# Mixing the rows of a graph by float32 products of 64x64x64 in the convolution layer and in the layer over eigenvectors

## What was changed

Both mixes call `mix_graphs`, which was there before, on the float32 rows themselves with 64x64 matrices held twice, in partitions 0 to 63 and 64 to 127. The rows' high and low parts are not made any more, and neither are those of the matrices. The way back of the last layer becomes four float32 products of 64x64x512 per group, at the four places of the array, from an operand that is not split. The results of the mix are laid out by graph in PSUM and copied by one ACT and one DVE instruction per group into high and low. In the convolution the operand `ax` has two buffers, the mix of g+1 is placed between the first and the second chunk of the hidden product of g, DVE does 2 pivot steps per group there instead of 6 and the others in the two following stages (1 and 2 per group), and the masks `perm` and `hot` are made during the groups instead of after them.

```diff
# convolution, GpSimd and ScalarE
-                p.tensor_tensor(ys[g % 2][1][:, :, :], rows(hT, g), ys[g % 2][0][:, :, :].bitcast(F32), ALU.subtract).then_inc(yl, 1)
...
-            nc.scalar.activation(ys[g % 2][0][:, :, :], rows(hT, g), ACT.Copy).then_inc(yh, 1)
...
+            def mixed_hi(g):
+                act.wait_ge(mix, g + 1)
+                if g == 1:
+                    act.wait_ge(lstm["hidden"], DONE)
+                a.activation(ax_by_graph[g % 2][0], by_graph(ps_mixed), ACT.Copy).then_inc(axh, 1)
             act.wait_ge(par_in, 32)
+            mixed_hi(0)
             for g in range(GROUPS):
...
+                hidden(g, 0)
+                if g + 1 < GROUPS:
+                    mixed_hi(g + 1)
+                if g and g + 2 < GROUPS:
+                    n1.scale(a, act, rows(hT, g + 2), g + 2)
+                hidden(g, 1)
...
# convolution, VectorE
+            def mixed_lo(g):
+                dve.wait_ge(axh, g + 1)
+                hi, lo = ax_by_graph[g % 2]
+                v.tensor_tensor(lo, by_graph(ps_mixed), hi.bitcast(F32), ALU.subtract).then_inc(axl, 1)
...
+            mixed_lo(0)
+            rows_in(2)
             for g in range(GROUPS):
...
+                if g + 1 < GROUPS:
+                    mixed_lo(g + 1)
+                if g and g + 3 < GROUPS:
                     rows_in(g + 3)
                 if g == 3:
-                    pivots = Seq(dve, c["vector_chain"])
                     ev.begin(v, pivots)
                 if g >= 3:
-                    for j in range(6 * (g - 3), min(6 * (g - 2), N - 1)):
-                        ev.step(v, pivots, j)
+                    pivot_steps(2)
...
# convolution, TensorE
+            def mix_group(g):
+                pe.wait_ge(n1.out, g + 1)
+                for ch in range(C):
+                    i = mix_graphs(t, ps_mixed, rows(hT, g), (A[0:N, 0:N], A[N:P, N:P]), ch)
+                i.then_inc(mix, 1)
+
+            def project(g, k):
+                f = slice(k * P, (k + 1) * P)
+                hi, lo = ax[g % 2]
+                if g:
+                    pe.wait_ge(hid, (g - 1) * HC + k + 1)
+                if k == 0:
+                    pe.wait_ge(axl, g + 1)
+                for ch in range(C):
+                    i = product(t, ps_hid[:, k], (w1s[0][:, ch, f], w1s[1][:, ch, f]), (hi[:, ch], lo[:, ch]), ch == 0, ch == C - 1)
+                i.then_inc(proj, 1)
+            pe.wait_ge(mat_done, 1)
             pe.wait_ge(READ, READS - 1)
+            mix_group(0)
+            transposes(2)
...
             for g in range(GROUPS):
-                y_hi, y_lo = ys[g % 2]
-                pe.wait_ge(yl, g + 1)
-                for ch in range(C):
-                    f = slice(ch * P, (ch + 1) * P)
-                    for r in range(TILES):
-                        i = product(t, ps_mix[:, ch, r * P:(r + 1) * P], (y_hi[:, r, f], y_lo[:, r, f]), (A[0][:, :], A[1][:, :]), True, True)
-                    i.then_inc(mix, 1)
...
+                project(g, 0)
+                if g + 1 < GROUPS:
+                    mix_group(g + 1)
+                if g and g + 3 < GROUPS:
                     transposes(g + 3)
...
+                for k in range(1, HC):
+                    project(g, k)
# last layer, ScalarE
-            a.activation(rows_of[g % 2][0], tiles_of(g), ACT.Copy).then_inc(xh, 1)
...
-                        a.activation(os_[g % 2][0], ps_p2[:, :, :], ACT.Copy).then_inc(oh, 1)
+                        a.activation(os_[g % 2], ps_p2[:, :, :], ACT.Copy).then_inc(od, 1)
# last layer, GpSimd and VectorE
-                p.tensor_tensor(rows_of[g % 2][1], tiles_of(g), rows_of[g % 2][0].bitcast(F32), ALU.subtract).then_inc(xl, 1)
...
-                        v.tensor_tensor(os_[g % 2][1], ps_p2[:, :, :], os_[g % 2][0].bitcast(F32), ALU.subtract).then_inc(ol, 1)
# last layer, TensorE
-                    for r in range(0, TILES, 2):
+                    for b in range(2):
                         if g == LAST:
-                            pe.wait_ge(ol_half, r // 2 + 1)
-                        i = product(t, ps_b[:, r:r + 2, :], (UT[0][:, :], UT[1][:, :]),
-                                    (o_hi[:, r:r + 2, :], o_lo[:, r:r + 2, :]), True, True)
+                            pe.wait_ge(od_half, b + 1)
+                        for half in range(2):
+                            k = slice(half * N, (half + 1) * N)
+                            i = t.matmul(ps_b[b * N:(b + 1) * N, 2 * half:2 * half + 2, :], UT[k, :], os_[g % 2][k, 2 * b:2 * b + 2, :],
+                                         start=True, stop=True, tile_position=(half * N, b * N))
                     i.then_inc(back, 1)
...
                 if 0 in stages:
-                    pe.wait_ge(xl, it + 1)
+                    pe.wait_ge(na.out, it + 1)
                     if it == 0:
-                        pe.wait_ge(u_lo, 4)
-                    mix_tiles(t, ps_mix, rows_of[it % 2], U).then_inc(mix, 1)
+                        pe.wait_ge(u_copied, 2)
+                    for ch in range(C):
+                        i = mix_graphs(t, ps_y[0], tiles_of(it), (U[0:N], U[N:P]), ch, BACK_ORDER)
+                    i.then_inc(mix, 1)
```

More of the change, by code:

```diff
@@ L537, in mix_graphs, with by_graph @@
     return i
+def by_graph(ps):
+    return ps.rearrange("p b c r n -> p b (c r) n")
 def edge_indices(ctx, nc):
@@ L558, in two @@
             return tuple(ctx.enter_context(nc.sbuf_tensor(name + h, shape, F32R)) for h in ("_hi", "_lo"))
-        self.all = two("wo", [P, C, D]), two("sw1", [P, C, P]), two("sw2", [P, D]), two("U", [P, P]), two("UT", [P, P])
+        self.all = two("wo", [P, C, D]), two("sw1", [P, C, P]), two("sw2", [P, D])
+        self.bases = tuple(ctx.enter_context(nc.sbuf_tensor(name, [P, 2 * P], F32)) for name in ("U", "UT"))
 class ScoreBuffers:
@@ L576, in two @@
             return tuple(ctx.enter_context(nc.sbuf_tensor(name + h, shape, F32R)) for h in ("_hi", "_lo"))
-        self.wa, self.norm, self.A = two("wa", [P, C * HID]), RowNorm(nc, ctx, sem, "n1", chain), two("ahat", [P, P])
+        self.wa, self.norm, self.A = two("wa", [P, C * HID]), RowNorm(nc, ctx, sem, "n1", chain), ctx.enter_context(
+            nc.sbuf_tensor("ahat", [P, P], F32))
+        ctx.enter_context(nc.sbuf_tensor("ahat_room", [P, P], F32))
 QUARTS = 4
@@ L606, in convolution_and_projections @@
             o_s = [part_c.enter_context(nc.sbuf_tensor(f"oS{u}", [P, C, GROUP], F32)) for u in range(2)]
-        ax = [sb(f"ax1{n}", [P, C, GROUP], F32R) for n in range(2)]
+        ax = [[sb(f"ax1{n}", [P, C, GROUP], F32R) for n in range(2)]]
         w2s = tuple(sb("w2" + h, [P, HC, D], F32R) for h in ("_hi", "_lo"))
@@ L616, in convolution_and_projections @@
             xt = [[part_c.enter_context(nc.sbuf_tensor(f"x2t{u}{n}", [P, C, GROUP], F32R)) for n in range(2)] for u in range(2)]
[L617 to L620, removed]
+        perm = sb("e_perm", [P, EC, E], F32R)
+        hot, both = (sb(n, [P, EC, 2, N], F32R) for n in ("e_hot", "e_both"))
+        sb("e_room2", [P, 1024])
         w1s, wqv = (tuple(z.rearrange(p, **{k: C}) for z in (wa[0][:, :], wa[1][:, :])) for p, k in (
@@ L624, in convolution_and_projections @@
         stats1, stats2 = sb("bn1_stats", [P, HC, GROUPS, 6]), sb("bn2_stats", [P, C, GROUPS, 6])
-        count, by_node, prod, runs = sb("e_count", [P, E]), sb("e_by_node", [P, E]), sb("e_prod", [N, E]), sb("e_runs", [P, E])
+        count = sb("e_count", [P, E])
+        with ExitStack() as part_a:
+            ax.append([part_a.enter_context(nc.sbuf_tensor(f"ax1b{n}", [P, C, GROUP], F32R)) for n in range(2)])
+        by_node, prod, runs = sb("e_by_node", [P, E]), sb("e_prod", [N, E]), sb("e_runs", [P, E])
+        ax_by_graph = [[z[:, :, :].rearrange("p c (r b n) -> p b (c r) n", r=TILES, b=2) for z in pair] for pair in ax]
         ps_tr = ctx.enter_context(nc.psum_tensor("c_tr", [P, TILES, D], F32))
-        ps_mix = ctx.enter_context(nc.psum_tensor("c_mix", [P, C, GROUP], F32))
+        ps_mixed = ctx.enter_context(nc.psum_tensor("c_mix", [P, 2, C, TILES, N], F32))
+        ps_mix = ps_mixed[:, :, :, :, :].rearrange("p b c r n -> p b (c r n)")
         ps_hid = ctx.enter_context(nc.psum_tensor("c_hid", [P, HC, GROUP], F32))
@@ L634, in convolution_and_projections @@
         w_in, par_in, e_in, set_, w_hi, w_lo = (sem("c_" + n) for n in ("w_in", "par_in", "edges_in", "set", "w_hi", "w_lo"))
-        degree, root, scaled, rowed, mat_done, mat_hi, mat_lo = (sem("gm_" + n) for n in (
-            "degree", "root", "scaled", "row", "matrix", "hi", "lo"))
+        degree, root, scaled, rowed, mat_done = (sem("gm_" + n) for n in (
+            "degree", "root", "scaled", "row", "matrix"))
         res_in, stored = ([sem(f"c1_{n}{u}") for u in range(SEMS)] for n in ("res_in", "stored"))
-        tr, yh, yl, mix, axh, axl, proj, hid, bn = (sem("c1_" + n) for n in (
-            "transposed", "y_hi", "y_lo", "mix", "ax_hi", "ax_lo", "project", "hidden", "bn"))
```

(108 more changed lines are left out.)

85 lines of the change are left out of this document (16 added, 69 removed).

## What the kernel has to compute

```python
# layer 1: features [128, 64, 256]
A_norm = A + jnp.eye(n)
deg = jnp.sum(A_norm, axis=0) + jnp.sum(A_norm, axis=1) - jnp.diagonal(A_norm)
A_hat = A_norm * rsqrt(deg)[:, None] * rsqrt(deg)[None, :]
agg = jnp.einsum('nm,bmd->bnd', A_hat, features)          # mixes the 64 rows of each graph
x = agg.reshape(-1, d)
h = relu(batchnorm(x @ W1.T + b1, g1, be1))               # 512 wide
out = batchnorm(h @ W2.T + b2, g2, be2)
# layer 3
_, U = jnp.linalg.eigh(L_norm)
agg = jnp.einsum('mn,bnd->bmd', U.T, features)            # mixes the rows
h = relu(agg @ W1 + b1)                                   # 128 wide
out = h @ W2 + b2
return jnp.einsum('nm,bmd->bnd', U, out)                  # mixes them back
# after every layer
x = _layernorm(x + layer(x))
```

## Where the time went without the edit

| what | value |
|---|---|
| time, median of 3 runs | 1951.66 us |
| the profiled execution's own time, and its span | 1943.91 us, 1942.1 us |
| busy: PE, DVE, ACT, POOL | 1854.8, 1489.5, 1132.8, 653.3 us |
| convolution, mix and hidden products | about 1108.7 to 1265 us |
| last layer | about 1801.5 to 1942 us |
| ScalarE's high part of a group's rows (L812, L2421) | 1.05 us |
| GpSimd's low part of a group's rows (L745, L2371) | 2.4 us |
| high and low of a mixed group, last layer (ACT L2441, DVE L2518) | 1.03, 1.22 us |
| high and low of a mixed half group, convolution (ACT L843, DVE L989) | 0.60, 0.69 us |
| low part on the way back (DVE L2532) | 1.21 us |
| one pivot step on DVE, start to start (L369, L370) | 0.50 us |
| eight transposes of a group (PE L515) | 1.06 us |

### Its profile

How to read it: one execution, slowest core, us unless ns; L and a number is a source line. 1 busy time by engine, 2 the same in 40 slices (tenths; PEclk the granted TensorE clock), 3 DMA queues, 4 the chain that set the end, 5 groups by cost and what they waited for, 6 DMA issues and landing times. The chain is left out here.

```text
span 1942.1 us, 33381 instructions
## 1 busy us (share of the span) xinstructions
PE 1854.8 (96%) x12153; PEld 1546.0 (80%) x12153; DVE 1489.5 (77%) x3949; ACT 1132.8 (58%) x1776; POOL 653.3 (34%) x1672
## 2 busy tenths in 40 slices
PE   7999999999999999999999999999799999799996
PEld 6777878888899999988877788867699434579896
DVE  7888865666676777788888899868565688889675
ACT  5555564544544545544444467667575798557676
POOL 3444422223233450000000076466443000108775
PEclk9999999999999999999999999999899999899999
DMA  4011010001000000100000043122221000014022
GB/s 136 23 34 66 1 45 1 1 1 44 1 2 1 2 1 1 44 1 1 1 1 1 26 154 109 44 66 89 74 71 61 1 1 1 11 34 132 30 70 88
DMA packets 61680, 71.33 MB, mean 37 GB/s; under 512 B 3782, under 2 KB 55244, under 8 KB 61516
## 3 DMA queue, kind: packets, MB, share of 16 engines
q1 hardware_dynamic: 61516, 69.20, 10.9%
HBM read 44.03 MB, written 25.17 MB: 36 GB/s over the span
## 5 line engine op out<-in xcount | busy, mean ns | idle before, releaser
L2046 ACT ACTIVATE l_gates<-l_acc,l_b 128x512 f32<-128x512 f32 (+1 forms) x408 | 239.9, 620 | 84.4 <-PE l_acc L480 82.6
L478 PE MATMUL l_acc<-l_x_hi,l_w1x_hi 128*128 128x336 f32 (+1 forms) x544 | 188.6, 347 | 1.1 <-ACT l_gates L2046 0.8
L480 PE MATMUL l_acc<-l_x_lo,l_w1x_hi 128*128 128x336 f32 (+1 forms) x544 | 187.6, 345 | 0.0
L479 PE MATMUL l_acc<-l_x_hi,l_w1x_lo 128*128 128x336 f32 (+1 forms) x544 | 187.4, 345 | 0.0
L478 PE MATMUL l_acc<-l_x_hi,l_w0x_hi 128*128 128x512 f32 x464 | 181.7, 392 | 3.3 <-ACT l_gates L2046 3.3
L1935 ACT ACTIVATE l_x_hi<-hT 128x512 fp32r<-128x512 f32 (+1 forms) x112 | 82.4, 786 | 173.6 <-PE l_acc L480 173.6
L480 PE MATMUL l_acc<-l_x_lo,l_w0x_hi 128*128 128x512 f32 x464 | 180.8, 390 | 0.0
L479 PE MATMUL l_acc<-l_x_hi,l_w0x_lo 128*128 128x512 f32 x464 | 180.8, 390 | 0.0
L2056 ACT ACTIVATE l_gates<-l_cell 128x512 f32<-128x512 f32 (+1 forms) x112 | 63.6, 568 | 169.8 <-DVE l_cell L2107 140.2
L249 POOL TENSOR_TENSOR bi_shifted<-bi_shifted 32x126 f32<-32x126 f32 (+61 forms) x62 | 18.0, 290 | 390.7 <-DVE bi_shifted L236 390.7
L1282 ACT ACTIVATE leaky<-sc_g 128x1024 f32<-128x1024 f32 x128 | 121.2, 1032 | 17.2 <-PE sc_g L1403 16.8
(11 more groups left out here) (511 smaller groups left out, 5886.2 us busy)
## 6 DMA issues: line engine op xcount, KB each, us to landing
xin<-in_x_t SPq DMA_DIRECT2D x16, 512.0 KB, 3.7
hidB<-in_x SPq DMA_DIRECT2D x16, 512.0 KB, 4.7
x<-hT SPq DMA_DIRECT2D x16, 512.0 KB, 3.1
hidB<-x SPq DMA_DIRECT2D x16, 512.0 KB, 3.8
x<-hidB SPq DMA_DIRECT2D x16, 512.0 KB, 2.9
attention_residual<-x SPq DMA_DIRECT2D x16, 512.0 KB, 3.9
out_x<-hT SPq DMA_DIRECT2D x16, 512.0 KB, 2.9
l_rawx<-in_wih SPq DMA_DIRECT2D x4, 1024.0 KB, 6.4
```

The costliest lines, as they stand in the source:

```text
L478: t.matmul(out, left[0], right[0], start=start, stop=False)
L479: t.matmul(out, left[1], right[0], start=False, stop=False)
L480: return t.matmul(out, left[0], right[1], start=False, stop=stop)
L2046: i = a.activation(gates[:, j, q, 0:n], acc[:, j, q, 0:n], FUNC[q], bias=b[:, o:o + 1])
```

## On the chip

The kernel now needs 3.1% less time.

The changed kernel takes 1890.1 us (median of four runs, 1889.65 to 1891.92) against 1951.5 us before: a ratio of 0.969, 95% interval 0.967 to 0.971, 61 us less. The profiler traced one execution of each kernel.

What follows compares the result with a forecast made beforehand. TensorE was taken to bound both changed stages. Gains of 24 less about 4 us in the convolution, 30 plus about 2 in the last layer, and 2 back for pivot steps made 50 us, so 1902 us, between 1888 and 1918.

Steps and rivals of the forecast that it cites:

- the start of the convolution: Sum term: about 4 us off the convolution's 24 us gain, for DVE still at the LSTM and for the edge ranks.
- the price of the new products: Both layers: float32 mix 1.16 us a group, last layer's way back 1.05 us, from the same products elsewhere in the kernel.
- period of 9.6 us for the convolution before: Steady convolution of the kernel before: about 12.5 groups in the 120 us window, 9.6 us each.
- 9.6 us of DVE with six pivot steps: Convolution: DVE's time for a group with six pivot steps, from which 2.0 and 0.2 us were taken to reach 7.4.
- the way to a slower kernel: Mix copies exposed with one PSUM buffer: +0.75 us a convolution group, +0.35 last layer, about 1970 us; slower 0.02.
- 7.4 of about 7.9 us: Changed convolution: DVE needs 7.4 us of a group, TensorE's period is about 7.9 us; called close.
- convolution, steady groups: Sum term: 16 groups at 1.5 us less TensorE time each, 24 us gained.
- the two stages that took the pivot steps: Sum term: 37 pivot steps moved into the next two stages, which TensorE bounds, cost 2 us.
- last layer with its ends: Sum terms: 16 groups at 1.9 us, 30 us gained, plus about 2 us at its two ends, where a split falls out.
- the base: The starting time from which the summed 50 us was taken to reach 1902 us; the prediction does not state it.

## Review

### Why the prediction was right, and where its sum was off

The forecast was 1902 us, between 1888 and 1918, and the kernel took 1890.1 us, near the lower edge. The mechanism was the forecast's: cheaper products on the engine that sets the pace. One term of its sum, the start of the convolution, was wrong.

**The main cause.** In both layers TensorE's matmuls set the pace, and the mix by three fp32r products of 128x128x128 was replaced by float32 products of 64x64x64 that run at four places of the array: 24 matmuls at 0.11 us each gave way to 32 products at 0.03 us each. A group's mix fell from 2.64 to 1.16 us and the way back of the last layer from 1.44 to 1.04 us. The period of a group fell from 9.28 to 7.71 us in the convolution and from 7.63 to 5.71 us in the last layer, with TensorE busy for 90 of 90 and 60 of 60 us of steady work afterwards. With the last layer changed alone the kernel took 1916.7 us, with both 1890.1: 35 us for the last layer and 27 for the convolution. With the convolution's new mix issued twice it took 1906.3 us, so TensorE's time there is the kernel's time. The Trainium skill, FP8 and Floating Point Precision, section TensorE Precision Notes, says that true FP32 makes four passes through the array; the old mix had three fp32r matmuls. The Trainium skill, TensorEngine Tiling (Array Packing), section Key Properties, says that different tiles can execute weight loads and matmuls in parallel. In the changed kernel's trace the fp32r products of 512 columns in the hidden layer follow each other after 0.234 us, 0.46 ns a column. By these two statements of the Trainium skill and this row an estimate for a float32 product of 64 columns at one of four places is 4 x 64 x 0.46 / 4 = 29 ns; the trace agrees, with 29 ns for one behind another.

**Right: the price of the new products.** They were priced by the same products elsewhere in the kernel, 1.16 us and 1.05 us a group; measured 1.16 and 1.04 (1.09 as the mean of all 16 groups). A group's period fell by 1.57 and 1.92 us, against a forecast of 1.5 and 1.9. The forecast's period of 9.6 us for the convolution before was too long, as it came from a window with slow groups of the start in it; steady it was 9.28. Its 9.6 us of DVE with six pivot steps has no row behind it either: DVE is busy for 8.8 of the steady 9.28.

**Right, and tested: what else the change had to bring.** The forecast took the copies of the mixed rows as hidden and gave their exposure as the way to a slower kernel. They are hidden because the mix stands one group ahead. With the same float32 mix and its joined copies put ahead of its own hidden products, TensorE waited 1.47 us in each group for DVE, the period was 9.42 us, and the kernel took 1923.0 us: the convolution's gain was gone. (The forecast had priced the copies, if all of them stood open, at 0.75 us a group more than before; at the old place, where the transposes covered part of them, it was 0.14.) Whether copies in halves would have saved the old place was not run. The Trainium skill, TensorEngine Tiling (Array Packing), section PSUM Bottleneck, warns that the copy out of PSUM may become the bottleneck once TensorE is four times faster. At the old place TensorE did wait for such a copy, though it was the delay of one copy and not an engine full of them. The moved place alone could not have given the gain either: TensorE was busy for 74.2 of 74.2 us in eight steady groups before. With the new mix issued twice at the new place, which holds TensorE for 2.02 us, the period was 8.65 us, and an estimate from it for the old mix's 2.64 us is 9.3 us, the period of before. DVE was forecast at 7.4 of about 7.9 us; it is at 85.33 of 90 us, or 7.3 of 7.71, so 0.4 us a group were left. With the pivot steps back in the convolution (six a group) it set the pace at 9.1 to 9.5 us, and the kernel took 1901.7 us.

**Off: the terms of the sum**, by the two traces (us):

| term | forecast | measured |
|---|---|---|
| convolution, steady groups | -24 | 16 x 1.57 = -25.1 |
| convolution, start and edge ranks (first five groups) | +4 | +1.3 |
| convolution, last three groups | 0 | -3.7 |
| convolution, hand-over to the second product | 0 | +1.8 |
| the two stages that took the pivot steps | +2 | +4.2 and +1.3 |
| last layer with its ends | -32 | -31.1 |
| ahead of the convolution | 0 | -0.6 |
| sum (rounded) | -50 | -52.0 |

The step that failed is the start of the convolution. The forecast saw that DVE is still at the LSTM there, and then at the edge ranks (work of DVE in groups 0 to 2 for the attention), and took 4 us off the gain for it. But that loss was already in the kernel before: TensorE waited there for DVE's copy of mixed rows for 3.2, 0.4 and 1.5 us, 5.0 us in the first five groups. The changed kernel waits for 3.9 us, in its first group. To the fifth group's last hidden product it is 52.3 us before and 45.7 us after, 6.6 us less; five steady groups give 7.8 us. The 1.3 us between them are about one mix, since by then the changed kernel has mixed one group more. So the start costs next to nothing against before, and it gives nothing either.

The end gives what the forecast did not see. In the last three groups nothing is left to transpose. Before, TensorE waited for DVE's copy instead (0.86 us in the first of them), and the groups took 9.2 to 9.4 us. With the mix one group ahead they take 6.9, 6.9 and 5.6 us, the last without a mix. The hand-over to the second product then takes 10.0 us instead of 8.2.

Whether the +2 for the moved pivot steps was too small is not settled. With all of them kept in the convolution the two later stages took 4.3 and 2.5 us less than in the changed kernel, but the clock differed too. The four traced kernels with the steps in the two later stages take 117.4 to 119.8 and 415.2 to 415.9 us for them, the three without 115.5 to 116.3 and 413.4 to 414.6. Of those with the steps the two that take longest in the first of these stages have a granted clock of 0.90 there, the other two of 0.92. Between two kernels at nearly the same clock there (0.92 with the new mix issued twice, 0.93 with all steps kept in the convolution) the difference is 2.0 and 1.8 us.

That the terms come to 52 us where the forecast said 50 is in part luck: terms missed by -2.7 and -3.7 us (start and last groups) and by +1.8 and +3.5 us (hand-over and the two later stages), and these nearly cancel.

**Off: the base.** The sum was taken from a trace and set against the timed median, and the profiled execution of the kernel before was a quick one. It had a mean granted clock of 0.988 and took 1943.9 us. Eleven of the 14 executions of that kernel timed beside the experiments had 0.981 to 0.983, at 1950.6 to 1954.4 us; one at 0.988 took 1944.4. The changed kernel had 0.981 to 0.983 in all of its four, at 1889.7 to 1891.9 us, and its profiled execution was the slowest of them. So the pair of traces shows the change about 9 us too small: 7.6 from the one and 1.8 from the other. A slower clock is seen at work in another trace: with the convolution still as before and only the last layer changed, TensorE fell to half its clock (1.2 GHz instead of 2.4) three times within the convolution, and once more 2 us before its end. The mean granted clock there was 0.96 instead of 1.00, and that part took 167.1 us instead of 162.5. The first fall came some 1.2 us after TensorE had gone on from an idle time of 3.2 us; the trace of the kernel before has the same idle time and no fall behind it. Why a given execution falls to the lower clock where it does was not settled.

### What to carry to other kernels

Small square products that a block-diagonal matrix had forced to full size can be cheaper in float32 at four places of the array than in three fp32r products at full size; price them by the same product elsewhere in the trace, then check TensorE's share of the stage. A shorter producer needs its consumer's copies hidden again and its neighbours' load looked at: here the gain needed the mix one group ahead (with copies joined to one per engine), four pivot steps a group taken off DVE, and the split taken off GpSimd. When a stage has a slow start, ask whether that wait is in the old kernel already; if it is, it is no cost of the change. When an order changes, compare the two kernels between points behind the same work: between the starts of the mixes the first five groups seem to gain 12.8 us here, but three of a group's four hidden products are missing from that stretch in the changed kernel, and to the fifth group's last hidden product it is 6.6.

### What was not expected of the hardware

- A float32 product of 64x64x64 costs 29 ns when 64 of them follow each other (0.94 us for 32). But a mix in the convolution holds TensorE for 1.09 us until the next transposes start, 0.15 us more. In the last layer, where the way back follows, whose products run at the same four places, it is 0.98 us. The Trainium skill, TensorEngine Tiling (Array Packing), section Key Properties, says that a change of tiling mode drains the engine; the trace agrees with that, at about 0.1 us for such a change.
- Executions of one and the same program lie 10 us apart, and their granted clocks with them: 1944.4 us at 0.988 and 1954.4 us at 0.981. Against a change worth 61 us this is a sixth, so the clock of a trace has to be looked at before its stages are compared.
